# Two low-rank stages issued as matmuls of 256 columns in place of 512

**Trace summary.** One profiled execution on the slowest core, in us unless ns is written; L12 is line 12 of the kernel. 1 busy time (PEld: TensorE's weight loads), 2 busy tenths in 40 slices (PEclk: granted clock), 3 DMA queues, 4 the chain that ended last, 5 costly groups with the idle time before them and its releaser, 6 DMA issues.

```text
span 1507.7 us, 18911 instructions
## 1 busy us (share of the span) xinstructions
PE 1486.6 (99%) x6528; PEld 1229.3 (82%) x6528; DVE 733.7 (49%) x829; ACT 444.1 (29%) x576; POOL 157.8 (10%) x121
## 2 busy tenths in 40 slices
PE   7999999999999999999999999999999999999996
PEld 6888888888888888888888888888888888888884
DVE  6333454445544464444744446445464444644444
ACT  5222332223322242222422224222242222422221
POOL 0000001011011011010110110101101101111012
PEclk9999999999999999999999999999999999999997
DMA  7232553336433374333733337333373333733224
GB/s 268 98 98 83 196 156 113 111 112 221 143 117 119 111 224 142 119 117 104 247 127 110 111 122 256 112 111 111 119 246 113 123 111 146 214 119 123 99 76 145
DMA packets 57359, 210.96 MB, mean 140 GB/s; under 512 B 7168, under 2 KB 10240, under 8 KB 52736
## 3 DMA queue, kind: packets, MB, share of 16 engines
q1 hardware_dynamic: 57344, 210.79, 41.8%
HBM read 177.21 MB, written 33.55 MB: 140 GB/s over the span
## 4 chain that ended last, share of the span: by engine, by line
PE 98%; POOL 0%; DVE 0%; ACT 0%; SPq 0%; DMA 0%; POOLq 0%; issue 0%; ACTq 0%
PE wx L526 93%; PE bx L481 4%; PE ta L493 2%; POOL y L348 0%; DMA w_raw<-wT 0%; SPq L131 0%; DVE t_parts L353 0%; DVE y_lo L353 0%; POOLq L46 0%; PE ta L551 0%; DVE y L370 0%; DVE x_lo L353 0%; ACT y_hi L225 0%; ACT x_hi L225 0%; ACT t_parts L225 0%
## 5 line engine op out<-in xcount | busy, mean ns | idle before, releaser
L526 PE MATMUL wx<-x_hi,w_hi 128*128 128x512 f32 x2048 | 798.0, 390 | 7.8 <-DVE w_lo L353 7.8
L526 PE MATMUL wx<-x_lo,w_hi 128*128 128x512 f32 x2048 | 797.8, 390 | 0.0
L526 PE MATMUL wx<-x_hi,w_lo 128*128 128x512 f32 x2048 | 797.6, 389 | 0.0
L353 DVE TENSOR_TENSOR w_lo<-w_raw,w_hi 128x1024 fp32r<-128x1024 f32 (+1 forms) x268 | 362.0, 1351 | 441.8 <-ACT w_hi L225 441.6
L225 ACT ACTIVATE w_hi<-w_raw 128x1024 fp32r<-128x1024 f32 (+1 forms) x268 | 272.8, 1018 | 696.6 <-PE wx L526 695.5
L526 PEld LDWEIGHTS wx<-x_hi,w_hi 128*128 128x128 f32 x2048 | 385.1, 188 | 87.8 <-DVE x_lo L353 7.7
L526 PEld LDWEIGHTS wx<-x_hi,w_lo 128*128 128x128 f32 x2048 | 385.1, 188 | 80.1
L526 PEld LDWEIGHTS wx<-x_lo,w_hi 128*128 128x128 f32 x2048 | 385.1, 188 | 80.0
L328 POOL TENSOR_TENSOR y<-x_hi,x_lo (+1 forms) x112 | 151.3, 1374 | 1331.9 <-DVE out_sb L397 1331.9
L225 ACT ACTIVATE y_hi<-y 128x512 fp32r (+1 forms) x128 | 77.8, 633 | 330.1 <-DVE y L370 330.1
L370 DVE TENSOR_TENSOR y<-wx,y 128x512 f32 (+1 forms) x128 | 82.4, 685 | 139.6 <-PE wx L526 139.6
(11 more groups left out here) (22 smaller groups left out, 145.3 us busy)
## 6 DMA issues: line engine op xcount, KB each, us to landing
w_raw<-wT SPq DMA_DIRECT2D x252, 512.0 KB, 3.3
x_raw<-xT SPq DMA_DIRECT2D x28, 1024.0 KB, 5.4
outT<-out_sb SPq DMA_DIRECT2D x56, 512.0 KB, 2.6
a_raw<-aT SPq DMA_DIRECT2D x64, 128.0 KB, 6.6
y<-xT SPq DMA_DIRECT2D x16, 256.0 KB, 4.3
outT<-y SPq DMA_DIRECT2D x8, 512.0 KB, 3.8
w_raw<-wT SPq DMA_DIRECT2D x16, 128.0 KB, 4.7
b_raw<-bT SPq DMA_DIRECT2D x8, 128.0 KB, 7.6
```

The costliest lines, as they stand in the source:

```text
L353: return nc.vector.tensor_tensor(out, a, b, SUB)
L526: last = nc.tensor.matmul(wx[u][t][:, :], w[c][:, own], x[:, cols], start=k == 0 and n == 0, stop=k == CHUNKS - 1 and n == 2)
```

**Starting point.**

| | before |
|---|---|
| time, median of 3 runs | 1509.46 us (1507.79 to 1509.49) |
| span of the profiled execution | 1507.7 us |
| TensorE busy, matmuls | 1486.6 us, 99% of the span, 6528 matmuls |
| TensorE busy, loads of the stationary block | 1229.3 us, 82%, 6528 loads |
| VectorE / ScalarE / GpSimd busy | 49% / 29% / 10% |
| chain that ended last, by engine | TensorE 98% |
| that chain, by line | large product 93%, `bx` 4%, `ta` 2% |
| granted TensorE clock, mean | 0.995 |
| GB/s, mean over the span | 140 |

**Reference program.**

```python
# x (8, 512, 2048), weight (8, 2048, 2048), A (8, 2048, 16), B (8, 16, 2048), ids (8,)
w = weight[ids]
x = x + einsum('bsi,boi->bso', x, w)
Bx = einsum('bni,bri->bnr', x, B[ids])
x = x + einsum('bnr,bor->bno', Bx, A[ids])      # scaling is 16 / 16 = 1
```

**Patch.** Each matmul of `times_b` and of `times_a` is written as two, one for columns 0 to 255 and one for columns 256 to 511 of the same PSUM bank, with the same stationary block in each. The flag that starts a bank is given with the first half alone. The large product and the tail's 16 matmuls are not touched.

```diff
+HTOK = TOKENS // 2
...
                 for t in range(2):
                     for n, part in enumerate((y_hi, y_lo)):
-                        last = nc.tensor.matmul(bx[:, :], b_parts[1 - u][:, t * P:(t + 1) * P],
-                                                part[:, t * TOKENS:(t + 1) * TOKENS],
-                                                start=is_first and t == 0 and n == 0,
-                                                stop=is_last and t == 1 and n == 1)
+                        for h in range(2):
+                            half = slice(h * HTOK, (h + 1) * HTOK)
+                            last = nc.tensor.matmul(bx[:, half], b_parts[1 - u][:, t * P:(t + 1) * P],
+                                                    part[:, t * TOKENS + h * HTOK:t * TOKENS + (h + 1) * HTOK],
+                                                    start=is_first and t == 0 and n == 0 and h == 0,
+                                                    stop=is_last and t == 1 and n == 1, skip_group_check=True)
                 last.then_inc(bx_done, 1)
...
                 for t in range(2):
-                    last = nc.tensor.matmul(ta[t][:, :], a_parts[u][:, t * P:(t + 1) * P], t_parts[:, :],
-                                            start=True, stop=True)
+                    for h in range(2):
+                        half = slice(h * HTOK, (h + 1) * HTOK)
+                        last = nc.tensor.matmul(ta[t][:, half], a_parts[u][:, t * P:(t + 1) * P], t_parts[:, half],
+                                                start=h == 0, stop=True, skip_group_check=True)
                 last.then_inc(ta_done, 1)
```

**Effect.** New time over old: 1.004, so close to no change.

The change took 1515.24 us (median of 4 runs, 1514.61 to 1515.69) against 1509.47 us of the kernel before (4 runs): a ratio of 1.004, 95% interval 1.0024 to 1.0056, so 5.8 us slower. The size hangs on the runs that are compared: of 13 later runs of the kernel before, eight took 1507.3 to 1508.0 us at a mean granted clock of 0.996 and five 1509.2 to 1509.5 at 0.995, and three of the four runs behind 1509.47 lie with the longer ones. Against the median of those 13, 1507.93 us, the change costs 7.3 us.

The account below looks back on a forecast made before the run. TensorE, 98% of the chain that ended last, was taken to bound the kernel. To about 1509.5 us it added 368 x 13.3 ns = 4.9 us and an unsized allowance for loads not fully hidden: 1515 us, range 1509 to 1532.

Parts of the forecast that it names:

- the path is TensorE's and nothing else pays: Whole kernel: chain that ended last is 98% TensorE; added matmul time goes to the end, no other engine's work moves.
- 13.3 ns of each matmul are not columns: Both low-rank stages: if paid per matmul with its load, a pair costs 0.24 us; 368 x 13.3 ns = 4.9 us.
- The load of the second half still hides: Low-rank pairs: a load of 0.085 us at 2.4 GHz, if all clock-bound, would hide behind a half's 0.1067 us.
- it could have cost up to 42 us: Low-rank pairs: load keeping 0.17 us, only one ahead, makes a pair 0.34 us; 368 add about 42 us, 1551 us.
- the 85 and 170 ns that the prediction set as bounds of a load: Load at the span's start took about 0.17 us at 1.2 GHz; 0.085 at 2.4 GHz if all clock-bound.
- The rival: Low-rank stages: 13 ns limit the columns' rate, two halves cost one whole, about 1509.5 us; within 0.2% had chance 0.19.
- a vague allowance: Low-rank loads: something between hidden and 42 us, near the hidden end, as part of 0.17 us should shrink; no size given.

**Why the prediction was right, and where it was so by luck.**

The main cause of the 5.8 us: TensorE is nearly the whole chain (98%), and in the stream each matmul with its load holds it for about 13.3 ns beyond its columns, so splitting 364 matmuls of the steady stream into halves adds 364 x 13.3 ns = 4.85 us. A fixed 20.0 ns for each of 119 stages, as a group of low-rank matmuls inside the large product is called here, adds 2.4 us. About 1 us came back at the two ends of the profiled execution, by the clock; that makes 6.2 us, by which the profiled spans differ.

- **That the path is TensorE's and nothing else pays.** Right. Its share of the chain stayed at 98%, and its only waits are the same three as before.
- **13.3 ns of each matmul are not columns, so a pair costs 0.24 us and the sum is 4.9 us.** Right. Halves stand 120.0 ns apart; with one pair, two pairs and four pairs in a stage the extra is 33.3, 46.7 and 73.3 ns: 13.3 for each pair, and 20.0 once. With the large product in halves too, all stayed at 120.0 ns.
- **The load of the second half still hides, though it could have cost up to 42 us.** Right, by little. With the low-rank matmuls cut into quarters of 128 columns, each with its own load, starts stood 111.7 ns apart and not the 66.7 of their columns (53.3) and the 13.3; a half gives a load 120.0. The 111.7 ns lie between the 85 and 170 ns that the prediction set as bounds of a load, from a row at the start of the span; loads as the cause of the 111.7 ns are likely, not shown. The Trainium skill, "TensorE: Matmul & The Clock Gate", section "LDWEIGHTS (loading the stationary operand)", gives a load's columns over 1.2 as its nanoseconds, an estimate of 107 for 128 columns; the quarters' pace agrees to 5 ns, if the load is what sets it.
- **The rival: the 13 ns are a limit on the columns' rate, and the split is free.** Wrong. The first half of a stage does take 113.3 ns, half of a whole matmul, but those from the third on take 120.0, and a long stream of halves does not fall back. What speaks for it stays unexplained: at 1.2 GHz matmuls of 512 columns stand 0.427 us apart, with nothing beyond the columns, and so do two halves; and the first piece of a stage takes about its share of 226.7 ns in quarters (57.5 ns) and pieces of 384 columns (170.8) too, by the means of the records' starts. The Trainium skill, "TensorE: Matmul & The Clock Gate", section "Back-to-back issue gap", gives 262 cycles for an isolated matmul of 256 columns at the high clock and 518 for 512, an estimate of 109 and 216 ns. This kernel's stream, with a load for each matmul, takes 120.0 and 226.7 and does not agree.
- **What the sum left out.** 20.0 ns per stage, 2.4 us in all: matmuls of 512 columns run uneven for about five starts behind a change of size (27.6 ns, of which the short first two halves give back 7.5) before they are back at 226.7. One pair in a stage sets it off as fully as four do. In its place stood only a vague allowance, since 1515 us is 0.6 us above the 1514.4 that 4.9 us make. The fit to 0.3 us is therefore partly luck: the steady stream cost 4.85 + 2.4 us, and in the profiled executions 0.86 us came back because the last `bx` stage happened to run at 2.4 GHz after the change and at 1.2 before. Against the 1507.93 us that the kernel before took in 13 later runs, the change costs 7.3 us, where 4.9 were added up.

What the 13.3 ns are stays open. Cutting the load from 128 to 32 columns moved a half from 120.0 to 117.8 ns only, so they hardly go by the load's length. Matmuls of 384 columns paid 16.7 ns on the mean of a stage, but 13.3 in the last two of eight, so whether the price is the same for that size is not shown. A matmul without a load of its own was not tried, so what belongs to the matmul and what to its load is not told apart.

**What to carry to other kernels.**

In a stream bound by TensorE, take the cost of a matmul from the distance between starts, and ask how much of it is columns: what is not is paid again for each piece that a matmul is cut into. Cut only while a piece, columns and price together, lasts longer than the pace that pieces with a load each can hold (here 256 columns did, 120.0 ns against 111.7, and 128 did not, 66.7), and change sizes as seldom as can be, for each change costs the matmuls behind it something too.

**What the runs showed of the hardware.**

- A change of size in the stream disturbs matmuls that were not changed: 233, 236, 228, 233 and 231 ns in place of 226.7, the same row behind four halves and behind eight. After one pair the row was the same in the stage's own whole matmuls.
- With the granted clock at 0.50, matmuls of 512 columns stand 427 ns apart, columns alone; at 1.00 they stand 226.7 apart, 13.3 above the columns. Two halves take 0.43 us at 0.50 and 0.24 at 1.00. In these rows the overhead shows at the high clock only.
- Matmuls of 384 columns stand 171, 175, 178, 185, 176, 182, 173 and 173 ns apart in a stage of eight; only the last two are 13.3 ns above their columns, as those of 256 are from the third on. The unrest lasts longer with them.
